# A two-layer graph attention kernel: layer 0's pair of score units moves to second place in a step

**Trace summary.** How to read it: one execution, slowest core, us unless ns; L and a number is a source line. 1 busy time by engine, 2 the same in 40 slices (tenths; PEclk the granted TensorE clock), 3 DMA queues, 4 the chain that set the end, 5 groups by cost and what they waited for, 6 DMA issues and landing times.

```text
span 1567.5 us, 42645 instructions
## 1 busy us (share of the span) xinstructions
PE 1478.9 (94%) x15148; PEld 1131.9 (72%) x15148; DVE 1083.2 (69%) x3412; ACT 1135.1 (72%) x2696; POOL 891.9 (57%) x1192
## 2 busy tenths in 40 slices
PE   6988999999999999999999999999999999999897
PEld 4666777777777777777677777777777677777765
DVE  5535766677676776766677676776767677677787
ACT  3544787777777777787777777777777777778687
POOL 3566755737467474754737467474754737464520
PEclk9988999999999999999999999999999999999999
DMA  4004332243212433232243212433223243313250
GB/s 135 15 15 188 117 126 98 109 149 122 109 55 109 149 122 123 84 127 103 109 149 122 109 55 109 149 122 123 88 115 110 109 149 115 116 35 143 95 229 15
DMA packets 88959, 173.17 MB, mean 110 GB/s; under 512 B 12464, under 2 KB 55984, under 8 KB 88752
## 3 DMA queue, kind: packets, MB, share of 16 engines
q1 hardware_dynamic: 88752, 170.46, 29.4%
HBM read 27.81 MB, written 8.39 MB: 23 GB/s over the span
## 4 chain that ended last, share of the span: by engine, by line
PE 66%; POOL 18%; ACT 8%; issue 5%; DVE 2%; DMA 0%; POOLq 0%; DVEq 0%; ACTq 0%
PE work L464 15%; PE turn L444 15%; PE score L477 8%; PE score L487 6%; PE work L515 5%; PE score L482 5%; PE work L521 4%; ACT prob L776 4%; PE work L599 4%; PE work L444 3%; POOL inv_norm L932 3%; POOL prob L955 2%; POOL parts L904 2%; POOL h_low L904 2%; POOL tok L864 2%
## 5 line engine op out<-in xcount | busy, mean ns | idle before, releaser
L642 DVE CUSTOM_DVE_ANT_0 prob<-score,mask_sb 128x512 f32<-128x512 f32 x768 | 522.3, 683 | 325.8 <-PE score L482 211.3
L776 ACT ACTIVATE prob<-prob,row_min 128x512 f32<-128x512 f32 x768 | 561.5, 731 | 108.4 <-DVE row_min L642 105.1
L785 ACT COPY prob_t<-turn 128x512 f32<-128x512 f32 x768 | 448.1, 585 | 251.3 <-PE turn L444 249.0
L444 PE MATMUL turn<-ident,prob 128*128 128x128 f32 x3072 | 466.3, 274 | 41.7 <-POOL prob L955 26.3
L444 PEld LDWEIGHTS turn<-ident,prob 128*128 128x128 f32 x3072 | 372.5, 140 | 152.6 <-POOL prob L955 39.6
L654 DVE SCALAR_TENSOR_TENSOR prob<-score,prob 128x512 f32<-128x512 f32 x512 | 350.6, 687 | 5.8 <-ACT prob L776 2.7
L955 POOL TENSOR_SCALAR prob<-prob,sum 128x512 f32<-128x512 f32 x256 | 177.2, 696 | 168.8 <-DVE sum L650 160.4
L482 PE MATMUL score<-stacks 128*128 128x512 f32 x512 | 237.0, 463 | 1.2 <-DVE row_min L642 1.1
L487 PE MATMUL score<-stacks 128*128 128x512 f32 x512 | 219.9, 437 | 0.9 <-DVE prob L654 0.8
L487 PEld LDWEIGHTS score<-stacks 128*128 128x128 f32 x512 | 96.7, 189 | 91.4 <-issue 85.1
L776 ACT ACTIVATION_READ_ACCUMULATOR prob<-prob,row_min 128x1 f32 x768 | 150.8, 196 | 0.0
(11 more groups left out here) (103 smaller groups left out, 2055.2 us busy)
## 6 DMA issues: line engine op xcount, KB each, us to landing
stacks<-parts SPq DMA_DIRECT2D x384, 256.0 KB, 2.5
stacks<-parts SPq DMA_DIRECT2D x256, 128.0 KB, 2.3
tok<-x_dram SPq DMA_DIRECT2D x16, 512.0 KB, 3.9
adj_raw<-adj_dram SPq DMA_DIRECT2D x32, 256.0 KB, 4.8
x_kept<-x_dram SPq DMA_DIRECT2D x16, 512.0 KB, 4.2
out_dram<-x_kept SPq DMA_DIRECT2D x16, 512.0 KB, 3.0
tok_v<-wq_dram SPq DMA_DIRECT2D x1, 256.0 KB, 4.1
tok_v<-wk_dram SPq DMA_DIRECT2D x1, 256.0 KB, 5.7
```

Source lines behind the costliest of these rows:

```text
L444: return nc.tensor.transpose(dst, src, ident[:, :])
L642: nc.vector.tensor_tensor_reduce(out=prob[:, r, :], in0=score_bank[plan.score_ring[u.n] % SCORE_BANKS][:, :], in1=(mask0, mask1)[layer][:, ...
L776: nc.scalar.activation(prob[:, r, :], prob[:, r, :], ACT.Exp, bias=row_min[:, r:r + 1], scale=-1.0, accum_out=total).then_inc(exped, 1)
L785: nc.scalar.copy(prob_t[:, u.n % TURN_RING].rearrange("p c q -> p (c q)"), turn_bank[u.n % 2][:, :]).then_inc(turn_copied, 1)
```

**Starting point.**

- time, median of 3: 1570.17 us
- the profiled execution's own time, its span: 1569.24 us, 1567.5 us
- granted TensorE clock, mean: 0.993
- busy: PE, PEld: 1478.9 us (94%), 1131.9 us (72%)
- busy: DVE, ACT, POOL: 1083.2 us (69%), 1135.1 us (72%), 891.9 us (57%)
- chain that ended last: PE 66%, POOL 18%, ACT 8%, issue 5%, DVE 2%

**Task.**

```python
h = relu(layernorm(x))                       # layer 0: 4 heads of 64
sim = where(adj, (h@Wq) @ (h@Wk).T * 64**-0.5, -max)
x = x + (softmax(sim) @ (h@Wv)) @ Wo + bo
h = relu(layernorm(x))                       # layer 1: 8 heads of 32
m = h @ map_w.T + map_b;  n = m / norm(m, per head)
cos_adj = (n @ n.T masked) > 0.1
p = softmax(where(adj, -1e10, (m@q_w.T+q_b) @ (m@k_w.T+k_b).T / sqrt(32)))
a = cos_adj * p
x = x + relu((a @ (h@gcn_map_w.T+gcn_map_b)) @ gcn_W.T / (a.sum(-1) + 1))
```

**Modification.** The order of the units in a step becomes Y, X, X, Y, Y, Y, so that the pair's scores are issued in the slot after that of the products with values. Some jobs take other slots: layer 0's keys, the two halves of the values and a finish among the fills, and a layer norm, the bias of the output projection and the two late splits among the steps.

```diff
-PATTERN = (("Y", 0), ("Y", 1), ("X", 0), ("X", 1), ("Y", 2), ("Y", 3))
+PATTERN = (("Y", 0), ("X", 0), ("X", 1), ("Y", 1), ("Y", 2), ("Y", 3))
 FILLS = (
-    ("k0", 1, 1, 1), ("v0", 1, 0, 6), ("out_proj", 0, 1, 7), ("v0", 1, 1, 8), ("finish", -2, 1, 9),
+    ("k0", 1, 1, 2), ("out_proj", 0, 1, 7), ("v0", 1, 0, 8), ("v0", 1, 1, 9), ("finish", -2, 1, 10),
...
 STEPS_AT = (
...
-    ("ln0_stats", 2, 0, 26), ("ln0_apply", 2, 0, 26), ("ln0_stats", 2, 1, 28), ("ln0_apply", 2, 1, 28),
+    ("ln0_stats", 2, 0, 25), ("ln0_apply", 2, 0, 25), ("ln0_stats", 2, 1, 28), ("ln0_apply", 2, 1, 28),
     ("factors", -1, 0, 27),
-    ("mask0", 2, 0, 27), ("mask1", 0, 0, 31), ("add_bo", 1, 0, 32), ("mask0", 2, 1, 35), ("mask1", 0, 1, 36),
-    ("q1_parts", 0, 1, 38), ("k1_parts", 0, 1, 39),
+    ("mask0", 2, 0, 27), ("mask1", 0, 0, 31), ("add_bo", 1, 0, 30), ("mask0", 2, 1, 35), ("mask1", 0, 1, 36),
+    ("q1_parts", 0, 1, 37), ("k1_parts", 0, 1, 38),
```

**After the run.** The kernel now needs 2.7% less time.

The changed kernel takes 1527.41 us (median of 4 runs, 1525.25 to 1530.19) beside 1570.07 us for the kernel before in the same comparison: ratio 0.9728, 95% interval 0.9713 to 0.9744, about 43 us faster. The forecast was 1559 us with a range of 1549 to 1571: the direction was right, but the 11 us forecast are a quarter of what came.

The account below looks back on a forecast made before the run. TensorE was taken to bound the kernel, busy over nine tenths. Closer starts over 112 steps (11 to 19 us), against 1 to 3 us of added waits, made about 11 us off: 1559 us, range 1549 to 1571.

Parts of the forecast that it names:

- TensorE sets the pace: In a steady stretch TensorE is busy over nine tenths with short waits; the largest named wait, for GpSimd, sums to 26.3 us.
- One change of tile shape less in each step: On TensorE the pair directly follows the products with values: 0.10 to 0.17 us saved in each of 112 steps, 11 to 19 us.
- The moved jobs clear a slot and cost nothing themselves: Jobs moved in the list clear the slot of the products with values; priced at nothing.
- One to 3 us of added waits: The pair's first weights, turned ahead of the products, lose about 2 us of slack; 1 to 3 us of added waits allowed.
- The strongest way to the other side: Lost slack becomes a 0.3 us wait at every step's first turn: 34 us against 14 saved, 1590 us; slower given 0.17.

**Why the prediction was right on the neighbours and wrong on the waits.**

The 43 us have two causes, and both come from where the pair (the scores of two layer 0 units, matmuls on 64-row tiles) and a few jobs stand. In each body, the stretch of eight steps that repeats, TensorE's matmuls start 1.65 us closer together, and its waits are 1.35 us shorter; 14 bodies make 23 and 19 us.

**TensorE sets the pace.** Right: busy and idle time of TensorE account for all of the 44.0 us by which the span fell.

**One change of tile shape less in each step, 0.17 us if leaving the products with values (32-column tiles) costs the same toward the pair as toward a 128x128 score.** Right, and leaving them does cost the same: the pair starts 0.99 us after the second half of the products, a score started 0.98 us after it. The step without waits went from 12.01 to 11.83 us; with the cosines and a turn put back between the products and the pair it took 12.01 us again. In 112 steps 0.18 us are 20 us. This term was mis-sized a little: the prediction gave 11 to 19 us and took 14, for fear that an fp32 successor costs more there, which it does not. The remaining 0.2 us a body of closer starts (3 us in all) is not traced to a cause; with the jobs moved and the old order kept, so with every change of tile shape still there, the starts came 0.29 us a body closer.

**The moved jobs clear a slot and cost nothing themselves.** They were priced at nothing, and this step failed. With the jobs moved and the old order the kernel took 1554.39 us against 1568.36 us; with the new order and the old jobs 1547.99 us. The jobs are worth 14 us by themselves and some 22 us on top of the order. They matter as cover. With the new order and only the layer norm, the bias and the late splits left in their old slots, one turn (the transpose of a unit's weights) waited 1.69 us a body where it waits 0.85 to 0.9 us in the changed kernel, and the kernel lost 9 us. With only TensorE's moved fills left in their old slots, the turn of layer 1's input waited 0.6 us a body, and 12 us were lost.

**One to 3 us of added waits, since the first weights of the pair are turned ahead of the products and lose some 2 us of slack.** This is the step that made the forecast miss most: the waits fell by 19 us. The lost slack is real, but it binds in one step of eight, where GpSimd has a split and a layer norm before the scaling (1.69 us with the order alone, 0.9 us in the changed kernel). What the prediction left out is that the pair's 1.06 us of scores, moved forward, cover other waits. One turn had waited 1.14 us for a scaling that stands on GpSimd behind an inverse norm of 2.93 us. It starts 3.71 to 3.75 us after the start of the products in every kernel tried, so the scaling comes no earlier; but with the pair ahead of it TensorE gets there later and waits 0.30 us (0.27 us with the order alone, 1.13 us with the jobs alone). With the pair issued behind this turn again, and nothing else changed, it waited 1.34 us. The query products of layer 0 no longer wait 0.55 us for the low halves of their input: that wait went in every run in which the pair is issued ahead of them, and stayed with the jobs alone. That the pair covers it too is read from the order of work; no run moved the pair behind these products alone.

**The strongest way to the other side was a wait of 0.3 us at the first turn of every step.** Not in the changed kernel, but the pair's place is that sensitive: with the pair issued last in its slot, 0.87 us later after the products, the kernel took 1571.0 us. 1.40 us a body of that were waits and 1.75 us starts, so the whole gain went.

The prediction read the waits as one sum over the span (26.3 us in 29 waits) and asked only whether it would grow. Listed by slot for one body, there were seven, at fixed slots (1.14, 0.55, 0.50, 0.48, 0.34, 0.32 and 0.09 us), each with its own work in front of it, and the order and the jobs acted on each of them differently. What stays open is which moved fill covers which wait: the keys, the two halves of the values and the finish were only tried together, and so were the layer norm, the bias and the splits.

**What to carry to other kernels.**

In a stream that TensorE limits, count the changes of tile shape and put the blocks with small tiles next to each other (here 20 us of 1570): take the price from the start-to-start time of whole steps without waits, in which both sides of each border are counted, not from the lengths of the matmuls. Then list the waits of one period by their slot, not summed over the span, and ask of each what the waiting engine will have in front of it in the new order: work moved ahead of a wait covers it, work moved behind it lays it bare. Jobs that can float are worth placing anew after a change of order. Order and placement are not additive (20 and 14 us apart, 43 us together), so here trying either alone undersold both.

**What the runs showed of the hardware.**

- At a change of tile shape TensorE's first weight load comes 0.17 to 0.20 us late, also between two small shapes (32-column to 64-row tiles), where this is paid once and not twice. A step with three such changes instead of four took 0.18 us less.
- Behind a turn (fp32, 128x128) the pair on 64-row tiles starts after 0.53 us and an fp32 block of the turn's own shape after 0.43 us, so that this border costs 0.10 us at its start.
- A switch from fp32 to float32r costs next to nothing. Behind an fp32 block the first float32r matmul starts early, after 0.36 us and not 0.43 us, and holds its successor back by as much: 0.31 to 0.32 us pass to the next start, and 0.23 us behind another float32r product. Both together are 0.67 to 0.68 us against 0.66 us. PE's rows in the kernel before, and then in the changed kernel a product behind a float32r one:

```profile
808.10 0.60 PE L444 MATMUL turn<-ident,prob 128*128 128x128 f32 x4
808.53 0.60 PE L444 MATMUL work<-ident,o_t 128*128 128x128 f32 x4
808.89 0.48 PE L482 MATMUL score<-stacks 128*128 128x512 f32 x1
809.21 0.60 PE L444 MATMUL turn<-ident,prob 128*128 128x128 f32 x4
```

```profile
801.31 0.40 PE L483 MATMUL score<-stacks 128*128 128x512 f32 x1
801.54 0.40 PE L488 MATMUL score<-stacks 128*128 128x512 f32 x1
```

- Behind a block of 64-row scores the next weight load starts 0.76 us after the last load ended, so the load of the next product is not hidden there. The row of the kernel before:

```profile
816.63 0.19 PEld L487 LDWEIGHTS score<-stacks 128*128 128x128 f32 x1 [0.76 <-issue]
```

- With turn, pair and cosines in this order in the pair's slot, TensorE waited 1.76 us in each body, and in 4 of 14 bodies its granted clock fell from 2.4 to 1.2 GHz behind that wait; the step in which it fell took 14.4 us instead of 13.6 us.
